# Spreading the rows of B and the time step over the partitions from fp32 coefficients, without bf16 pieces

**Trace summary.** How to read it: one execution, slowest core, us unless ns; L and a number is a source line. 1 busy time by engine, 2 the same in 40 slices (tenths; PEclk the granted TensorE clock), 3 DMA queues, 4 the chain that set the end, 5 groups by cost and what they waited for, 6 DMA issues and landing times. The chain is left out here.

```text
span 621.3 us, 6420 instructions
## 1 busy us (share of the span) xinstructions
PE 502.5 (81%) x1536; PEld 237.4 (38%) x1536; DVE 559.2 (90%) x1034; ACT 368.1 (59%) x639; POOL 462.9 (75%) x436
## 2 busy tenths in 40 slices
PE   3746978977798699979988899889997987689592
PEld 2312423433343244333444434343434334245461
DVE  3059999999999999999999999999999999894846
ACT  3472755294629475677468736957576745361463
POOL 3136868776878786888899897889799978778623
PEclk9969979997999899999999999989999998799797
DMA  3051133112311231013221130221122222100000
GB/s 75 17 171 62 41 103 102 68 42 92 106 69 36 97 107 68 34 70 102 68 85 38 68 119 25 83 100 58 61 86 75 81 68 85 34 2 1 17 26 26
DMA packets 27588, 41.41 MB, mean 67 GB/s; under 512 B 5718, under 2 KB 19232, under 8 KB 27552
## 3 DMA queue, kind: packets, MB, share of 16 engines
q1 hardware_dynamic: 27552, 41.02, 20.2%
HBM read 38.65 MB, written 2.36 MB: 66 GB/s over the span
## 5 line engine op out<-in xcount | busy, mean ns | idle before, releaser
L610 POOL TENSOR_TENSOR prod<-h,csb 128x1024 f32<-128x1024 f32 x128 | 302.5, 2365 | 79.6 <-issue 47.4
L1355 PE MATMUL y_ps<-prod,ident 128*128 128x512 f32 x512 | 250.3, 614 | 1.5 <-DVE yg L967 1.5
L781 ACT ACTIVATE decay<-dt,nega 128x512 f32<-128x512 f32 x256 | 167.0, 711 | 13.0 <-DVE h L1041 12.8
L1355 PEld LDWEIGHTS y_ps<-prod,ident 128*128 128x128 f32 x512 | 100.9, 198 | 84.2 <-issue 79.0
L1346 PE MATMUL b_ps<-S,sel 99*128 99x512 bf16 x128 | 51.5, 404 | 55.3 <-DVE h L1041 55.1
L1033 DVE TENSOR_TENSOR bu_ps<-b_ps,dx 128x512 f32<-128x512 f32 x128 | 86.5, 676 | 6.3 <-PE b_ps L1346 3.3
L1033 DVE TENSOR_TENSOR b_ps<-b_ps,dx 128x512 f32<-128x512 f32 x128 | 87.9, 686 | 0.5 <-POOL dx L554 0.5
L1041 DVE TENSOR_TENSOR_SCAN h<-decay,carry,bu_ps 128x512 f32<-128x512 f32 x64 | 81.2, 1269 | 0.0
L1041 DVE TENSOR_TENSOR_SCAN h<-decay,carry,b_ps 128x512 f32<-128x512 f32 x64 | 80.2, 1253 | 0.0
L1041 DVE TENSOR_TENSOR_SCAN h<-decay,bu_ps 128x512 f32<-128x512 f32 x64 | 77.3, 1208 | 0.0
L1041 DVE TENSOR_TENSOR_SCAN h<-decay,b_ps 128x512 f32<-128x512 f32 x64 | 76.3, 1192 | 0.0
(11 more groups left out here) (186 smaller groups left out, 666.5 us busy)
## 6 DMA issues: line engine op xcount, KB each, us to landing
csb<-c_rows SPq DMA_DIRECT2D x64, 512.0 KB, 3.7
xa<-in_L_attn_x_dram SPq DMA_DIRECT2D x8, 256.0 KB, 5.0
xres<-in_L_attn_x_dram SPq DMA_DIRECT2D x8, 256.0 KB, 4.8
out_dram<-ob SPq DMA_DIRECT2D x6, 256.0 KB, 2.5
out_dram<-ob SPq DMA_DIRECT2D x4, 128.0 KB, 1.8
win_n<-in_L_attn_W_in_dram SPq DMA_DIRECT2D x1, 256.0 KB, 3.0
c_rows<-coef SPq DMA_DIRECT2D x8, 32.0 KB, 1.6
w<-in_L_ffn_W_dram SPq DMA_DIRECT2D x3, 48.0 KB
```

The costliest lines, as they stand in the source:

```text
L610: last = nc.gpsimd.tensor_tensor(prod[:, u % RING, :, :], h[:, u % RING, :, :], cbc, ALU.mult)
L781: nc.scalar.activation(decay[:, place, i, :], dt[:, par, i, :], ACT.Exp, scale=nega[:, i, u:u + 1]).then_inc(s["decay_ready"], 1)
L1355: last = nc.tensor.matmul(y_ps[i][:, :], ident[:, :], prod[:, u % RING, i, :], start=(u == 0), stop=(u == NS - 1))
```

**Timings so far.**

- median of 3 runs: 623.82 us (622.98 to 625.13)
- the profiled execution: 623.12 us, span 621.3 us
- VectorE (DVE) busy: 559.2 us, 90% of the span
- TensorE (PE) busy: 502.5 us, 81%
- GpSimd (POOL) busy: 462.9 us, 75%
- ScalarE (ACT) busy: 368.1 us, 59%
- TensorE's granted clock, mean: 0.946 of full speed

**Task.**

```python
params = xc @ W_x.T                       # (batch, time, 33)
B_coef = params[..., :16]
C_coef = params[..., 16:32]
log_dt = params[..., -1:]
dt = softplus(log_dt @ W_dt.T + b_dt)     # (batch, time, 256)
A_bar = exp(dt[..., None] * -exp(A_log))  # 16 states
Bu = dt[..., None] * B_coef[:, :, None, :] * xc[..., None]
# over time:  h = A_bar * h + Bu ;  y = sum over states of h * C
y = (y + xc * D) * silu(z)
```

**Modification.** The coefficient product gives 33 rows in place of 99. The three-way split and its constants go. ScalarE copies the rows once to fp32, into one of two buffers, and both the store of C and the spreads of B and of the time step read that copy; the 0/1 matrix becomes fp32 with 33 rows.

```diff
-        sel = sb("sel", [ROWS, NS + 1, 128], BF16)
+        sel = sb("sel", [COEF, NS + 1, 128])
-        wxT = sb("wxT", [128, HALVES, PIECES, COEF])
+        wxT = sb("wxT", [128, HALVES, COEF])
-        S = sb("S", [ROWS, 2, T], BF16)
-        coef = sb("coef", [COEF, T])
+        coef = sb("coef", [COEF, 2, T])
...
             def coef_(n, par):
                 wait(act, "a_wx", n)
-                if n > 0:
-                    act.wait_ge(s["c_stored"], 16 * n)
-                nc.scalar.activation(coef[:, :], W["wx"][0:COEF, :], ACT.Copy).then_inc(s["a_coef"], 1)
-
-            def hi(n, par):
-                wait(act, "a_wx", n)
-                wait(act, "a_S", n - 1)
-                nc.scalar.activation(hib[:, :], W["wx"][0:ROWS, :], ACT.Copy).then_inc(s["a_hi"], 1)
-
-            def mid(n, par):
-                wait(act, "a_rem1", n)
-                nc.scalar.activation(mib[:, :], rem1[:, :], ACT.Copy).then_inc(s["a_mid"], 1)
+                if n > 1:
+                    act.wait_ge(s["c_stored"], 16 * (n - 1))
+                wait(act, "b_ready", n - 2)
+                nc.scalar.activation(coef[:, par, :], W["wx"][0:COEF, :], ACT.Copy).then_inc(s["a_coef"], 1)
...
-            def rem1_(n, par):
-
-                wait(dve, "a_hi", n)
-                nc.vector.scalar_tensor_tensor(out=rem1[:, :], in0=hib[:, :], scalar=later[:, 0:1],
-                                               in1=W["wx"][0:ROWS, :], op0=ALU.mult, op1=ALU.add).then_inc(s["a_rem1"], 1)
-
-            def S_(n, par):
-
-                wait(dve, "a_mid", n)
-                wait(dve, "b_ready", n - 2)
-                nc.vector.scalar_tensor_tensor(out=S[:, par, :], in0=mib[:, :], scalar=later[:, 1:2], in1=rem1[:, :],
-                                               op0=ALU.mult, op1=ALU.add).then_inc(s["a_S"], 1)
...
             def wx(n, par):
...
-                take("wx", "a_rem1", n)
+                take("wx", "a_coef", n)
                 for i in range(HALVES):
-                    last = nc.tensor.matmul(W["wx"][0:ROWS, :], wxT[:, i, :, :].rearrange("p a b -> p (a b)"), xc[:, par, i, :],
+                    last = nc.tensor.matmul(W["wx"][0:COEF, :], wxT[:, i, :], xc[:, par, i, :],
...
             def ld(n, par):
...
-                wait(pe, "a_S", n)
+                wait(pe, "a_coef", n)
                 take("ld", "a_dt", n)
-                nc.tensor.matmul(W["ld"][:, :], sel[:, NS, :], S[:, par, :], start=True, stop=True)\
+                nc.tensor.matmul(W["ld"][:, :], sel[:, NS, :], coef[:, par, :], start=True, stop=True)\
...
             def spread(n, par, u):
...
                 if u == 0:
-                    wait(pe, "a_S", n)
+                    wait(pe, "a_coef", n)
+                    if n == 0:
+                        pe.wait_ge(s["sel_ready"], 1)
                 wait_unit(pe, "scanned", n, u - B_BANKS, HALVES)
-                nc.tensor.matmul(b_ps[u % B_BANKS][:, :], sel[:, u, :], S[:, par, :], start=True, stop=True)\
+                nc.tensor.matmul(b_ps[u % B_BANKS][:, :], sel[:, u, :], coef[:, par, :], start=True, stop=True)\
```

More of the change, by code:

```diff
@@ L35 @@
 COEF = 2 * NS + 1
-PIECES = 3
-ROWS = PIECES * COEF
 PG = 3
@@ L85, in build @@
         nega = sb("nega", [128, HALVES, NS])
-        unit_of = sb("unit_of", [ROWS, COEF], BF16)
-        sel = sb("sel", [ROWS, NS + 1, 128], BF16)
+        sel = sb("sel", [COEF, NS + 1, 128])
         spread9 = sb("spread9", [PATHS, GROUPS, PG, PR], BF16)
-        later = sb("later", [ROWS, PIECES - 1])
         mk = sb("mk", [DM, 3])
@@ L111, in build @@
         xc = sb("xc", [128, 2, HALVES, T])
-        hib = sb("hib", [ROWS, T], BF16)
-        rem1 = sb("rem1", [ROWS, T])
-        mib = sb("mib", [ROWS, T], BF16)
-        S = sb("S", [ROWS, 2, T], BF16)
         dt = sb("dt", [128, 2, HALVES, T])
@@ L173, in build @@
         names = """front_loaded consts_loaded win_loaded xa_loaded0 xa_loaded1 xres_loaded0 xres_loaded1 ob_free
-            ident_ready sel_ready pool_const taps_ready wT_done wT_copied aexp_ready vec_const
-            a_stats a_mv a_rstd a_xr a_tr a_xT a_zx a_zxc a_silu a_zs a_wx a_coef a_hi a_rem1 a_mid a_S a_ld a_dt a_dx diag_ready
+            ident_ready sel_ready pool_const taps_ready wT_done wT_copied wx_copied aexp_ready vec_const
+            a_stats a_mv a_rstd a_xr a_tr a_xT a_zx a_zxc a_silu a_zs a_wx a_coef a_ld a_dt a_dx diag_ready
             b_ready bu_ready decay_ready c_stored c_loaded0 c_loaded1 c_loaded2 c_loaded3 scanned prod_ready y_added y_skip yg_ready
@@ L239, in build @@
                 ["a_xT", "mask_2", "c1_n"],
-                ["coef", "hi"],
+                ["coef"],
                 [],
-                ["mid"],
+                [],
                 ["c1_xf"],
@@ L258, in build @@
                 [],
-                ["rem1", "c1_xstats"],
-                ["S"],
+                ["c1_xstats"],
+                [],
                 [],
@@ L487, in c_store @@
                 wait(sp_, "a_coef", n)
-                sp_.dma_start(c_rows[par], coef[NS:2 * NS, :]).then_inc(s["c_stored"], 16)
+                sp_.dma_start(c_rows[par], coef[NS:2 * NS, par, :]).then_inc(s["c_stored"], 16)
             def c_load(k):
@@ L515, in _ @@
             nc.gpsimd.memset(identb[:, :], 0.0)
-            nc.gpsimd.memset(unit_of[:, :], 0.0)
             nc.gpsimd.memset(ob[:, 0, 0:1], 0.0).then_inc(s["ob_free"], 16)
-            nc.gpsimd.memset(spread9[:, :, :, :], 0.0)
-            nc.gpsimd.memset(later[:, :], -1.0).then_inc(s["pool_const"], 1)
+            nc.gpsimd.memset(spread9[:, :, :, :], 0.0).then_inc(s["pool_const"], 1)
             pool.wait_ge(s["pool_const"], 1)
@@ L526, in _ @@
                                     base=0, pattern=[[-PG, GROUPS], [-1, PG], [0, PR]], channel_multiplier=1)
[L527 to L534, removed]
             pool.wait_ge(s["vec_const"], 1)
@@ L787, in unit @@
                     decays(m, m % 2, v)
-            pieces = {"a_xT": a_xT, "zx0": zx(0), "zx1": zx(1), "silu_x": silu_x, "silu_z": silu_z, "hi": hi, "coef": coef_, "mask_0": masks(0), "mask_1": masks(1), "mask_2": masks(2),
-                      "mid": mid, "dt_act": dt_act, "a_norm": a_norm, "c1_n": c1_n,
+            pieces = {"a_xT": a_xT, "zx0": zx(0), "zx1": zx(1), "silu_x": silu_x, "silu_z": silu_z, "coef": coef_, "mask_0": masks(0), "mask_1": masks(1), "mask_2": masks(2),
+                      "dt_act": dt_act, "a_norm": a_norm, "c1_n": c1_n,
                       "c1_xf": c1_xf, "c2_n3": c2_n3, "c2_n4": c2_n4, "c1_xfT": c1_xfT, "c2_xm": c2_xm, "c2_tanh": c2_tanh, "c2_ohT": c2_ohT, "w1_0": hidden(0),
@@ L900, in rest @@
             def rest():
-                dve.wait_ge(s["pool_const"], 2 + PIECES)
-                nc.vector.tensor_copy(sel[:, 0:NS, :], unit_of[:, 0:NS].unsqueeze(2).broadcast_to([ROWS, NS, 128]))
-                nc.vector.tensor_copy(sel[:, NS:NS + 1, :], unit_of[:, 2 * NS:COEF].unsqueeze(2).broadcast_to([ROWS, 1, 128]))\
+                dve.wait_ge(s["ident_ready"], 1)
+                nc.vector.tensor_copy(sel[:, 0:NS, :], ident[0:COEF, 0:NS].unsqueeze(2).broadcast_to([COEF, NS, 128]))
+                nc.vector.tensor_copy(sel[:, NS:NS + 1, :], ident[0:COEF, 2 * NS:COEF].unsqueeze(2).broadcast_to([COEF, 1, 128]))\
                     .then_inc(s["sel_ready"], 1)
@@ L908, in rest @@
                 dve.wait_ge(s["wT_done"], WIN_BANKS + 2)
[L909 to L912, removed]
+                nc.vector.tensor_copy(wxT[:, :, :].rearrange("p h c -> p (h c)"), setup_banks[WIN_BANKS + 1][:, 0:HALVES * COEF])\
+                    .then_inc(s["wx_copied"], 1)
                 dve.wait_ge(s["aexp_ready"], 1)
@@ L1042, in unit @@
                                                  ALU.mult, ALU.add).then_inc(s["scanned"], 1)
-            pieces = {"a_stats": a_stats, "rem1": rem1_, "S": S_, "gate": gate,
+            pieces = {"a_stats": a_stats, "gate": gate,
                       "c1_rr": c1_rr, "c1_xstats": c1_xstats,
@@ L1242, in wx @@
                 if n == 0:
-                    pe.wait_ge(s["wT_copied"], WIN_BANKS + 1)
+                    pe.wait_ge(s["wx_copied"], 1)
                 wait(pe, "a_silu", n, 1)
-                take("wx", "a_rem1", n)
+                take("wx", "a_coef", n)
                 for i in range(HALVES):
-                    last = nc.tensor.matmul(W["wx"][0:ROWS, :], wxT[:, i, :, :].rearrange("p a b -> p (a b)"), xc[:, par, i, :],
+                    last = nc.tensor.matmul(W["wx"][0:COEF, :], wxT[:, i, :], xc[:, par, i, :],
                                             start=(i == 0), stop=(i == HALVES - 1))
```

**Effect.** The edit cost 8.2% of the run time.

The kernel after the change takes 674.64 us (median of 4 runs, 673.96 to 678.43) against 623.82 us: a ratio of 1.082 with a 95% interval of 1.078 to 1.086. It is 51 us slower. The profiled execution of the kernel after is the slowest of these, 678.43 us, so the spans of the two profiles lie 55.3 us apart.

What follows compares the result with a forecast made beforehand. VectorE sets the pace before; TensorE takes it over in full chunks, +14 us. Early chunks win some 1 us each and the start some 2 us, in sum +10 us: 634 us, within 622 to 646.

Steps and rivals of the forecast that it cites:

- The price of a spread: On TensorE, each spread: 0.86 us in fp32 against 0.22 in bf16, 10.9 us more a chunk, whatever the number of rows.
- The full chunks: Four to five chunks: TensorE needs 68 us where VectorE would need 63.5; about 3 us more each, +14 us.
- ends of the pipeline: In a full chunk on TensorE: about 1 us off 69.2 us, for pipeline ends that no longer stand alone.
- The early chunks: Without the second layer's work, TensorE needs about 63.3 us, VectorE still sets the pace; some 1 us won each.
- The start and the end: A shorter chain to the first spread wins some 2 us at the start; the end changes little.
- The other side: TensorE's idle time and pipeline ends absorb the longer spreads, VectorE keeps the pace throughout: 610 us; chance of faster 0.13.

**Why the prediction had the direction and missed the size.**

The forecast was 634 us, slower, within 622 to 646; the kernel after took 674.64 us.

**The main cause.** The change makes the spread a product of 33 rows among products of 128, and TensorE pays 0.39 us for going into such a product and out of it again, on top of the fp32 product's own 0.86 us, while it is the engine that sets the pace. Padding the same fp32 product with zero rows to 128, with all else as changed, brought 674.64 us down to 637.91 us: 36.7 of the 51 us went with the shape. (The mean granted clock was 0.954 to 0.961 before the padding and 0.967 to 0.972 with it, so a small part may be the clock.) The whole in three measured parts: with a cheap bf16 spread padded to 128 rows, that takes the first piece alone and leaves the two correction pieces out, the removal of the split gave 611.78 us, 12.2 us less than the 623.97 us of the kernel before (this keeps one bf16 conversion on ScalarE); the fp32 product in its place added 26.1 us (637.91); the 33 rows added 36.7 us (674.64).

**What bounds the kernel.** The prediction said that VectorE sets the pace before and that the pace passes to TensorE in full chunks. That held: VectorE was busy 65.62 of 66.30 us in a full chunk before; after, TensorE was busy 74.93 of 75.80 us and VectorE waited 60.6 us in all for spreads.

**The price of a spread, the step that failed.** The prediction set it at 0.86 us in fp32 against 0.22 us in bf16, and expected 33 rows in place of 99 to leave that price alone. The fp32 part was right: padded with zeros to 128 rows, or to 65, the spread holds TensorE 0.86 us. The rows were not: the border between 33 and 128 rows was put at nothing. With 33 rows the product ahead of the spread holds 0.52 us instead of 0.43, the spread's two records 0.53 and 0.52 us, and the first record behind it 0.53: 0.39 us more. Times 17 products a chunk that would be 6.6 us. In the trace five of the 17 follow a product of 9 rows, or of 9 or 33 columns, and pay for the way in with either shape; 12 times 0.39 and 5 times the 0.19 of the way out is 5.6 us. Full chunks measured 76.6 us on average with 33 rows and 70.2 us with 128; the two that had a granted clock of 1.00 with either shape lie 5.9 and 5.2 us apart.

The trace of the kernel before had a sign of it that the prediction does not use: where a product of 33 rows, the scores, follows four records of `add_up`, those held 1.81 us and not 1.72, as its timeline shows:

```profile
295.04 1.88 PE L1355 MATMUL y_ps<-prod,ident 128*128 128x512 f32 x4
296.85 1.06 PE L1300 MATMUL w_ps<-wo,h 33*128 33x9 f32 x8
```

Few columns do the same. In that trace four records of `add_up` ahead of a product of 32 columns hold 1.81 us too:

```profile
291.10 1.88 PE L1355 MATMUL y_ps<-prod,ident 128*128 128x512 f32 x4
292.91 1.04 PE L1294 MATMUL w_ps<-xm,wo 128*32 128x512 f32 x2
```

The change itself makes the coefficient product one of 33 columns in place of 99, and the record ahead of it went from 0.43 to 0.52 us. This is paid once a chunk and stands in all kernels measured here after the change, padded or not.

**What the shape does.** In the trace of the kernel after, weights for a product of 128 rows load during the product ahead of it, 0.43 us early. Where 33 follow on 128 rows, or 128 on 33, the load starts together with its own product, after a wait of 0.09 us; where 33 follow on 33 it comes 0.43 us early again. So it is the border that costs, and not the 33 rows. A bf16 spread of 33 rows showed the same gaps ahead and behind (0.3 us in all); a spread padded to 65 rows showed none. The Trainium skill, in "TensorEngine Tiling (Array Packing)", Key Properties, says that a change of the tiling mode, as against a change of tile within one mode, drains TensorE, and its Tiling Modes list rows in strips of 64 and 32 beside the full 128. The trace agrees as far as it goes: the wait and the late load stand at every border between 33 and 128 rows. That the number of rows picked the mode here is inferred from 33 and 65 rows, not seen.

**The full chunks.** +3 us for each of four to five was forecast; with the price that the forecast assumed, which the spread padded to 128 rows has, the four full chunks came out 3.4 us longer (70.2 against 66.8), and the time at 637.91 us, near the predicted 634. With 33 rows they are 9.8 us longer. The 1 us that the forecast took off for ends of the pipeline had no row behind it; with the padded spread TensorE's busy time in a full chunk rose by 9.3 us on average, where 10.9 us were added.

**The early chunks.** The forecast left VectorE the pace there and some 1 us gain each, on 63.3 us of TensorE work. With the spread padded to 128 rows the three early chunks together went from 185.8 to 183.2 us, as forecast. With 33 rows TensorE was busy all 63.70 and 65.70 us of the second and third, and the three took 193.5 us.

**The start and the end.** The first scan began 1.4 us earlier, near the 2 us forecast. The end was said to change little, a second term that was too small: the stretch from the last chunk's first scan took 9.6 us longer, and still 5.4 us longer with the padded spread, as that chunk spreads its rows too.

**The other side.** The prediction's rival, that TensorE's idle time would absorb the longer spreads, with 610 us, did not come true in full chunks even with the spread padded to 128 rows. The 610 us themselves were well placed for a cheap spread: 611.78 us were measured with a bf16 one.

**What to carry to other kernels.**

A product is priced by its neighbours as well as by its own columns: read it from the start of the one ahead to the second start behind it, and look whether the weight load comes early. Fewer rows were not cheaper here; 33 rows between products of 128 cost 0.39 us more than the same product padded with zeros, and the padding took one memset. Before work is moved to an engine with idle time, compare what it adds with that idle time: here 10.9 us a chunk, at the best shape tried, against some 7 us.

**What was not expected of the hardware.**

The number of rows of a product changed the cost of the products next to it: the last record ahead of an fp32 product of 33 rows held TensorE 0.52 us instead of 0.43, and the first one behind it 0.53. In bf16 the same shape made a spread of 0.22 us one of 0.32 us and charged as much again to each neighbour. Products of 65 or 99 rows next to products of 128 showed none of this, and neither did 33 rows behind 33. A product of 32 or 33 columns made the record ahead of it 0.52 us long as well.
